# Tiles 0 and 1 pass the up weights block by block, in a new order of the engines up to tile 6

## The chip, the cores and the metric

The kernel runs on the eight cores of one Trainium2 chip. The metric is device time in microseconds, that of the slowest core. A core has TensorE (PE), VectorE (DVE), ScalarE (ACT), GpSimd (POOL) and SyncE (SP), which here only starts transfers. The engines run their own lists of instructions in order and wait for each other by semaphores; nothing is exchanged between cores.

## The reference, cut to what matters

Four conditioned layers follow each other on x of shape (2, 1024, 256). The change touches the first, a gated feed-forward layer with quantised activations and ternary down weights, and the condition's products that later layers use:

```python
scale = cond @ norm_w.T + 1.0
h = x * (scale[:, None, :] * rsqrt(mean(x * x, -1) + EPS))
val, gate = split(h @ up_w.T, 2, axis=-1)         # up_w: 2048 x 256
h = val * gelu(gate)
x = act_quant(h) @ weight_quant(down_w).T + x     # per-row scale; weights -1, 0, 1
```

Behind it come a low-rank adapter whose two weight matrices are made from the condition (16 MB of generator weights, here 16 pieces of 1 MB), an attention block with a gated feed-forward layer, and a normalisation with a bias made from the condition.

## The kernel before

Each core holds one batch's 1024 tokens as eight tiles of 128 and does the first two layers for all of them. The first layer is done tile by tile. x is turned by TensorE (`turn_x`, L1006), scaled and split into a high and a low half (`HH`, `HL`; `split_xt`, L712, and one copy on ScalarE, L559). The up weights come in four blocks of 512 columns, in the order gate, value, gate, value (`RAW`, L326; 512 KB each); ScalarE copies a block to its high half (`up_halves`, L536, `upH`), VectorE subtracts for the low half (L728, `upL`).

I call the product of one tile with one block a unit. It is six matmuls of 512 columns (L1047): high x times high weights, low times high, high times low, each over two halves of the 256 inputs. `up(t, half)` is two units, gate and value, so a tile takes four. Units go round three PSUM banks: unit n waits until the gelu (a gate) or `hidden` (a value) of unit n - 3 has read its bank. ScalarE does `gelu` (L547), VectorE `hidden` (gelu times value, L818) and `quantise` (maximum, scale, rounding, L821 to 833), TensorE turns the quantised tile (`turn_quantised`, L1071), ScalarE copies it (L554), TensorE multiplies by the down weights (`down`, L1081), VectorE adds to x (`x1`, L738). The down weights become ternary in `ternary` (L730), after ScalarE's sum of absolute values (L575) and `sum_down` (L1051).

Between these TensorE does the condition's products: eight columns (`condition`, L1002, two output columns each) and five rows (`condition_rows`, L1021: two from bias rows, three from weights), and the 16 generated pieces (`generate`, L1056), each on 1 MB from a ring of four (L315; a load of piece d waits until piece d - 4 is used). `WARM` counts matmuls on constants at the start.

The order on every engine is written by hand. TensorE: turn tiles 0 to 3, all of tile 0, all of tile 1, the sum, the five rows, the eight columns, a piece, turned tile 0, a piece, down(0), tile 2, and so on; x's second half is turned in tile 2. Up to tile 6 it uses 13 of the 16 pieces. SP: condition, scale weights, x's first half (512 KB), the four blocks, down weights, small weights, bias rows, then the pieces, with x's second half behind the third.

Of the kernel before, what the change touches and what calls it, by code (L numbers as in the profile page):

```python
# [24 lines left out]
P = 128  # L25
W = 512
# [26 lines left out]
GEN_AT = ((0, 0), (1, 1), (1, 1), (1, 1), (1, 2), (2, 2))  # L53
# [10 lines left out]
WARM = (4, 8)  # L64
# [3 lines left out]
XT_BANKS = ((6, 7), (3, 5))  # L68
TURN5_BANKS = (4, 6)
# [58 lines left out]
def build(nc, xT, x, condT, smallW, upT, downT, genT, bddT, wdT, wuT, bduT, bd, bu,  # L128
          qkvT, woT, ghT, outT, outb, rows3, out):
    ctx = ExitStack()  # L130
    with ctx:
# [133 lines left out]
        ld_x = [sem(f"ld_x{i}") for i in range(NC)]  # L265
        xt_mm, ld_brow, hh_made = sem("xt_mm"), sem("ld_brow"), sem("hh_made")
        ld_up = [sem(f"ld_up{i}") for i in range(4)]
# [6 lines left out]
        dsum_made, dsum_mm, down_ready = sem("dsum_made"), sem("dsum_mm"), sem("down_ready")  # L274
        up_high, up_split, xt_split, ms0_made, rs0_made = (sem(n) for n in (
# [32 lines left out]
        def _(sp):  # L308
            def load_x(c):
                sp.dma_start(X[:, 4 * c:4 * c + 4, :], x[:, 4 * c:4 * c + 4, :]).then_inc(ld_x[c], 16)  # L310
# [6 lines left out]
            def load_base():  # L317
                sp.wait_ge(up_split, 4)
                for t_, s_ in ((baseD, wdT), (biasD, bddT), (baseU, wuT), (biasU, bduT)):
                    sp.dma_start(t_[:, :], s_).then_inc(ld_base, 16)  # L320
# [4 lines left out]
            for s in range(4):  # L325
                sp.dma_start(RAW[:, s, :, :], upT[:, :, UPCOL[s]:UPCOL[s] + W]).then_inc(ld_up[s], 16)  # L326
# [29 lines left out]
        def _(gp):  # L356
# [32 lines left out]
            gp.wait_ge(ms0_made, 4)  # L389
            rstd(rs0[:, 0:4], ms0[:, 0:4], 1.0 / D, EPS).then_inc(rs0_made, 1)  # L390

            gp.wait_ge(vec_mm, 1)
            gp.wait_ge(bc_mm, 1)
            nc.gpsimd.memset(QT[:, :, :, RANK:SLOT].bitcast(F32), 0.0).then_inc(qt_zeros, 1)
            gp.wait_ge(ms0_made, NT)
            rstd(rs0[:, 4:8], ms0[:, 4:8], 1.0 / D, EPS).then_inc(rs0_made, 1)
            gp.wait_ge(xt_split, NC)
# [60 lines left out]
        def _(act):  # L458
            def mean_squares(c):
                act.wait_ge(ld_x[c], 16)  # L460
                for t in range(4 * c, 4 * c + 4):
# [74 lines left out]
            def up_halves(s):  # L536
                act.wait_ge(ld_up[s], 16)
                c = UPCOL[s]
                nc.scalar.activation(upH[:, :, c:c + W], RAW[:, s, :, :], ACT.Copy).then_inc(up_high, 1)  # L539

            def gelu(t, half):
                u = 2 * t + half
                act.wait_ge(rs0_made, t // 4 + 1)
# [3 lines left out]
                nc.scalar.activation(HID[:, t % 2, half * W:(half + 1) * W], PS[:, (2 * u) % 3, :],  # L547
                                     ACT.Gelu, scale=rs0[:, t:t + 1]).then_inc(gelu_made, 1)

            def turned_quantised(v):  # L550
                act.wait_ge(qt_mm, v + 1)
                if v >= 2:
# [989 lines left out]
```

## Time and profile before

| | us |
|---|---|
| median of 3 runs (223.43 to 223.98) | 223.6 |
| the profiled execution | 223.81 |
| its span on the slowest core (core 4) | 221.8 |
| spans of cores 0 to 7 | 218.5, 216.2, 219.7, 219.0, 221.8, 215.6, 217.9, 218.3 |
| busy on core 4: TensorE, VectorE, ScalarE, GpSimd | 196.5, 135.7, 106.9, 56.2 |

The span runs from the first to the last instruction of a core; the execution's time holds 2.0 us more. In a timeline a row gives start, duration, engine, line, operation, output and inputs with their shape and how many instructions are merged; brackets tell idle time of the engine ahead of it and what ended it. TensorE's rows overlap a little, so the distance between starts is the better price. The granted clock is 1.00 at 2.4 GHz and 0.50 at 1.2 GHz.

### The profile page before, as it was taken

What the parts mean: (1) busy time and instruction counts of PE and PEld (TensorE: products, weight loads), DVE (VectorE), ACT (ScalarE), POOL (GpSimd) and SP (SyncE); (2) the same over time, 40 slices, a digit from 0 to 9 for tenths busy, and PEclk for the clock granted to TensorE, in tenths of its full rate; (3) what the DMA queues carried; (4) which work ended last, traced back from release to release, by engine and by line L of the source; (5) the groups of instructions that cost most, each with busy time, mean ns of one, the idle gap of its engine ahead of it and who ended that gap; (6) DMA issues with size and microseconds to landing.
All of it is one profiled execution on the core that took longest, in us unless ns stands there. A gap on an engine that the chain in (4) does not pass through costs nothing.

```text
span 221.8 us, 3953 instructions; the slowest of 8 cores (215.6 to 221.8 us)
## 1 busy us (share of the span) xinstructions
PE 196.5 (89%) x1551; PEld 143.2 (65%) x1551; DVE 135.7 (61%) x266; ACT 106.9 (48%) x217; POOL 56.2 (25%) x59
## 2 busy tenths in 40 slices
PE   6719989999999999998898998989989898989990
PEld 6616777676766676686687656665545454569990
DVE  2235859249547484499567899898989001155544
ACT  2138423224312233256576648687677999432110
POOL 1002000002300040274052380059999400010003
PEclk9967995999999999999999999999999999999998
DMA  4999995888775999100000296000000000000001
GB/s 61 176 245 266 284 378 192 292 241 285 235 204 207 349 325 405 58 0 0 0 3 0 47 326 247 0 0 3 1 3 0 3 0 3 0 0 3 0 0 47
DMA packets 7109, 27.11 MB, mean 122 GB/s; under 512 B 946, under 2 KB 2164, under 8 KB 4788
## 3 DMA queue, kind: packets, MB, share of 16 engines
q1 hardware_dynamic: 7092, 26.88, 38.8%
q8 instruction: 12, 0.20, 0.4%
q14 instruction: 5, 0.04, 0.0%
HBM read 26.61 MB, written 0.26 MB: 121 GB/s over the span
## 4 chain that ended last, share of the span: by engine, by line
PE 59%; DVE 18%; DMA 8%; ACT 6%; SPq 4%; issue 3%; POOL 1%; POOLq 0%; DVEq 0%
PE PS L1047 14%; DVE NM L914 9%; PE PS L990 8%; DMA downRaw<-in_downT 8%; PE PS L1067 7%; PE PS L1290 6%; PE PS L1468 5%; PE PS L1219 4%; PE PS L1424 3%; PE PS L1088 3%; ACT PT L657 3%; SPq L326 3%; PE PS L1078 1%; PE PS L1002 1%; DVE st L824 1%
## 5 line engine op out<-in xcount | busy, mean ns | idle before, releaser
L914 DVE TENSOR_REDUCE NM<-PS 128x1 f32<-128x512 f32 (+1 forms) x64 | 40.6, 683 | 4.3 <-PE PS L1219 3.8
L657 ACT ACTIVATE PT<-PS 128x512 f32<-128x512 f32 x64 | 33.5, 640 | 4.5 <-PE PS L1290 4.1
L1047 PE MATMUL PS<-upH,HH 128*128 128x512 f32 x64 | 22.1, 428 | 6.5 <-ACT upH L539 5.4
L547 ACT ACTIVATE HID<-PS,st 128x512 f32<-128x512 f32 x16 | 10.9, 687 | 30.9 <-PE PS L1047 24.2
L371 POOL TENSOR_SCALAR st<-st 128x4 f32<-128x4 f32 (+2 forms) x8 | 1.5, 193 | 88.8 <-ACT junk L464 32.3
L818 DVE SCALAR_TENSOR_TENSOR HID<-PS,st,HID 128x512 f32<-128x512 f32 x16 | 11.9, 747 | 18.5 <-PE PS L1047 18.5
L1047 PE MATMUL PS<-upH,HL 128*128 128x512 f32 x64 | 20.4, 401 | 0.0
L1047 PE MATMUL PS<-upL,HH 128*128 128x512 f32 x64 | 20.2, 398 | 0.0
L1290 PE MATMUL PS<-PT,VS 128*32 128x256 f32 x256 | 18.4, 387 | 1.5 <-ACT PT L657 1.1
L1219 PE MATMUL PS<-KS,QS 64*128 64x256 f32 (+1 forms) x96 | 15.6, 374 | 4.5 <-DVE NM L914 3.7
L1047 PEld LDWEIGHTS PS<-upH,HH 128*128 128x128 f32 x64 | 11.3, 197 | 11.2 <-issue 7.7
L1067 PE MATMUL PS<-ring,cond 128*32 128x256 f32 x256 | 17.6, 408 | 0.0
L1219 PEld LDWEIGHTS PS<-KS,QS 64*128 64x128 f32 x96 | 8.3, 184 | 13.1 <-issue 11.1
L1424 PE MATMUL PS<-QS,KS 64*128 64x256 f32 x128 | 13.7, 298 | 1.3 <-ACT QS L634 0.8
L1047 PEld LDWEIGHTS PS<-upH,HL 128*128 128x128 f32 x64 | 12.4, 194 | 3.0
L1047 PEld LDWEIGHTS PS<-upL,HH 128*128 128x128 f32 x64 | 12.3, 192 | 2.9
L1424 PEld LDWEIGHTS PS<-QS,KS 64*128 64x128 f32 x128 | 10.5, 185 | 5.1 <-ACT PT L657 2.5
L554 ACT ACTIVATE QTS<-PS 128x1024 bf16<-128x1024 bf16 x8 | 8.2, 1023 | 9.4 <-PE PS L1078 9.4
L1067 PEld LDWEIGHTS PS<-ring,cond 128*32 128x32 f32 x256 | 7.4, 115 | 6.4 <-issue 2.9
L1290 PEld LDWEIGHTS PS<-PT,VS 128*32 128x32 f32 x256 | 6.2, 108 | 6.7 <-ACT PT L657 2.6
L530 ACT ACTIVATE KS<-PS 128x512 fp32r<-128x512 f32 x15 | 8.3, 595 | 4.4 <-PE PS L1184 4.3
L386 POOL TENSOR_TENSOR X<-X,buB 128x512 f32<-128x512 f32 (+1 forms) x3 | 4.9, 1649 | 21.6 <-PE PS L1107 19.8
(205 smaller groups left out, 412.1 us busy)
## 6 DMA issues: line engine op xcount, KB each, us to landing
ring<-in_genT SPq DMA_DIRECT2D x16, 1024.0 KB, 7.2
RAW<-in_upT SPq DMA_DIRECT2D x4, 512.0 KB, 13.1
ghRaw<-in_ghT SPq DMA_DIRECT2D x4, 512.0 KB, 7.1
X<-in_x SPq DMA_DIRECT2D x2, 512.0 KB, 15.4
downRaw<-in_downT SPq DMA_DIRECT2D x1, 1024.0 KB, 17.0
ooRaw<-in_outT SPq DMA_DIRECT2D x1, 1024.0 KB, 9.9
qkvRaw<-in_qkvT SPq DMA_DIRECT2D x1, 768.0 KB, 8.8
smallSB<-in_smallW SPq DMA_DIRECT2D x1, 448.0 KB, 18.7
```

Source lines behind the costliest of these rows:

```text
L530: nc.scalar.activation((QS if kind == "Q" else KS)[:, p:p + pairs, tokens], PS[:, bank, :].rearrange("p (a n) -> p a n", a=pairs), ACT.Cop ...
L547: nc.scalar.activation(HID[:, t % 2, half * W:(half + 1) * W], PS[:, (2 * u) % 3, :], ACT.Gelu, scale=rs0[:, t:t + 1]).then_inc(gelu_made, 1)
L657: nc.scalar.activation(PT[:, e % PTS, :], PS[:, exp_bank(e), :], ACT.Exp, scale=0.25).then_inc(exp_made, 1)
L818: nc.vector.scalar_tensor_tensor(h, PS[:, (2 * u + 1) % 3, :], rs0[:, t:t + 1], h, ALU.mult, ALU.mult).then_inc(hid_made, 1)
L914: nc.vector.tensor_reduce(dst, src, AX.X, ALU.max, negate=True).then_inc(s1_read[bank], 1)
L990: mm = nc.tensor.matmul(dst, stationary[a], moving[b_], start=(first and n == 0), stop=(last and n == 2))
L1047: mm = nc.tensor.matmul(PS[:, n % 3, :], (HH, HL)[a][c][:, k, cols], (upH, upL)[b_][:, k, w:w + W], start=(a, b_, k) == (0, 0, 0), stop=(b ...
L1067: mm = nc.tensor.matmul(PS[32 * j:32 * j + 32, 4 + d // PIECES, 0:D], cond2[:, 32 * e:32 * e + 32], ring[:, d % RING, first:first + D], st ...
L1219: mm = nc.tensor.matmul(PS[:, unit_bank(n + j), cols], QS[rows, p, P * a:P * a + P], KS[rows, p, keys], start=True, stop=True)
L1290: mm = nc.tensor.matmul(PS[32 * h:32 * h + 32, 7, 0:OWN], VS[:, kt, 4 * g + h, :], PT[:, (4 * J + h) % PTS, OWN * kk:OWN * kk + OWN], star ...
L1424: mm = nc.tensor.matmul(PS[:, exp_bank(e + j), OWN * kk:OWN * kk + OWN], KS[rows, p, P * kt:P * kt + P], QS[rows, p, :], start=True, stop= ...
L1468: mm = nc.tensor.matmul(PS[:, 5 + f % 3, OWN * vg:OWN * vg + OWN], (ghH, ghL)[a][:, k, ws], (A5H, A5L)[b_][:, k, :], start=(a, b_, k) == ( ...
```

## The change

The first transfers become smaller: x's first half comes as two parts of two tiles, the first block as its two halves; the second x part stands behind block 1, x's second half behind the first piece. Tiles 0 and 1 go through block 0, then both through block 1, then 2, then 3 (`UP_UNITS`). Squares, reciprocal roots, turning and splitting of x follow in three parts (two tiles, two tiles, four tiles). The matmuls on constants go from 12 to 8, all but two of them ahead of the first columns.

Quantising of tiles 0 and 1 comes after the four `hidden` of both, the ternary weights after hidden(2,0). The sum, the turned tile 0 and `down(0)` move behind tile 2 and the first half of tile 3. The eight columns are issued in pairs between pieces and products behind up(3,0), and VectorE's copy of them (`vec_ready`) stands between hidden(2,1) and quantise(2). The five rows move to tiles 4 and 5, in two banks that change, each with its own copy on ScalarE. x's second half is turned behind up(3,1). Up to tile 6, 12 pieces are used instead of 13; the piece left out follows in tile 6. GpSimd's zeroing of `QT` waits for all five rows. In the diff functions that are only cut to parts (`x_high`, `split_xt`, `row_copy`, `condition_row`) are left out; `up_unit` is `up` for one unit, with waits for single halves of block 0.

```diff
-GEN_AT = ((0, 0), (1, 1), (1, 1), (1, 1), (1, 2), (2, 2))
+TILE_HALVES = ((0, 0), (1, 0), (0, 1), (1, 1)) + tuple((t, half) for t in range(2, 8) for half in range(2))
+UP_UNITS = (((0, 0, 0), (1, 0, 0), (0, 0, 1), (1, 0, 1), (0, 1, 0), (1, 1, 0), (0, 1, 1), (1, 1, 1))
+            + tuple((t, half, vg) for t in range(2, 8) for half in range(2) for vg in range(2)))
...
-WARM = (4, 8)
+WARM = (6, 0, 2, 0)
...
         def _(sp):
-            def load_x(c):
-                sp.dma_start(X[:, 4 * c:4 * c + 4, :], x[:, 4 * c:4 * c + 4, :]).then_inc(ld_x[c], 16)
+            def load_x(part):
+                first, last = ((0, 2), (2, 4), (4, 8))[part]
+                sp.dma_start(X[:, first:last, :], x[:, first:last, :]).then_inc(ld_x[part], 16)
 
...
             sp.dma_start(cond1[:, :], condT).then_inc(ld_cond, 16)
             sp.dma_start(smallSB[:, 0:D], smallW[:, 0:D]).then_inc(ld_scale, 16)
             load_x(0)
-            for s in range(4):
-                sp.dma_start(RAW[:, s, :, :], upT[:, :, UPCOL[s]:UPCOL[s] + W]).then_inc(ld_up[s], 16)
+            for k in range(KD):
+                sp.dma_start(RAW[:, 0, k, :], upT[:, k, UPCOL[0]:UPCOL[0] + W]).then_inc(ld_up[k], 16)
+            for s in range(1, 4):
+                sp.dma_start(RAW[:, s, :, :], upT[:, :, UPCOL[s]:UPCOL[s] + W]).then_inc(ld_up[s + 1], 16)
+                if s == 1:
+                    load_x(1)
             sp.dma_start(downRaw[:, :, :], downT).then_inc(ld_down, 16)
             sp.dma_start(smallSB[:, D:], smallW[:, D:]).then_inc(ld_small, 16)
             for n, t_ in enumerate((bu, outb)):
                 sp.dma_start(ROWS[0:1, D * n:D * n + D], t_).then_inc(ld_brow, 16)
             for d in range(2 * PIECES):
                 load_gen(d)
-                if d == 2:
-                    load_x(1)
+                if d == 0:
+                    load_x(2)
                 if d == 6:
                     load_base()
                 if d == 9:
...
             act.wait_ge(scale_ready, 1)
-            act.wait_ge(xt_mm, KD)
-            nc.scalar.activation(HH[0][:, 1, :], PS[:, XT_BANKS[0][1], :], ACT.Copy,
-                                 scale=VEC[:, 1:2]).then_inc(hh_made, 1)
+            x_high(0)
             up_halves(0)
+            mean_squares(0)
+            gelu(0, 0)
             up_halves(1)
-            mean_squares(0)
+            gelu(1, 0)
             up_halves(2)
             up_halves(3)
-            for t in range(6):
+            x_high(1)
+            mean_squares(1)
+            gelu(0, 1)
+            gelu(1, 1)
+            for t in range(2, 6):
                 gelu(t, 0)
-                if t == 1:
-                    act.wait_ge(bc_mm, 1)
-                    for t_, bank, half in ((alphaA, 6, 0), (alphaF, 6, 1), (l3add, 7, 0), (buB, 7, 1), (outbB, 4, 1)):
-                        nc.scalar.activation(t_[:, :], PS[:, bank, D * half:D * half + D], ACT.Copy).then_inc(bc_read, 1)
-                gelu(t, 1)
-                if t == 0:
+                if t == 2:
                     act.wait_ge(ld_down, 16)
                     nc.scalar.activation(dwn[:, :, :], downRaw[:, :, :], ACT.Abs, accum_out=dsum).then_inc(dsum_made, 1)
+                if t == 3:
+                    turned_quantised(1)
+                if t == 4:
+                    row_copy(0)
+                if t == 5:
+                    row_copy(3)
+                    row_copy(4)
+                gelu(t, 1)
+                if t == 4:
+                    row_copy(1)
+                    row_copy(2)
                 if t == 5:
                     x1_high(0)
-                if t >= 1:
-                    turned_quantised(t - 1)
-                if t == 2:
-                    mean_squares(1)
+                turned_quantised(0 if t == 2 else t - 1)
+                if t == 3:
+                    mean_squares(2)
...
 
-            for t in range(6):
-                hidden(t, 0)
+            split_xt(0)
+            up_low(0)
+            up_low(1)
+            hidden(0, 0)
+            up_low(2)
+            hidden(1, 0)
+            up_low(3)
+            split_xt(1)
+            hidden(0, 1)
+            hidden(1, 1)
+            quantise(0)
+            quantise(1)
+            hidden(2, 0)
+            ternary()
+            for t in range(2):
+                nc.vector.tensor_scalar(deq[:, t:t + 1], amax[:, t:t + 1], dmean, None, ALU.mult).then_inc(deq_made, 1)
+            for t in range(2, 6):
+                if t > 2:
+                    hidden(t, 0)
+                if t == 3:
+                    x1(0)
+                if t == 5:
+                    x1(3)
+                    down_weights()
                 hidden(t, 1)
-                quantise(t)
-                if t >= 1:
-                    x1(t - 1)
-                if t == 1:
+                if t == VEC_TILE:
                     dve.wait_ge(vec_mm, 1)
                     nc.vector.tensor_copy(VEC[:, 2:10], PS[:, 5, 4:20:2]).then_inc(vec_ready, 1)
-                if t == 2:
-                    split_xt(1)
+                if t == 3:
+                    split_xt(2)
+                quantise(t)
+                if t >= 3:
+                    x1((1, 2, 4)[t - 3])
                 if t == 4:
                     dve.wait_ge(ld_base, 64)
                     nc.vector.scalar_tensor_tensor(baseD[:, :], biasD[:, :], 0.1, baseD[:, :], ALU.mult, ALU.add)
                     link(nc.vector.scalar_tensor_tensor(baseU[:, :], biasU[:, :], 0.1, baseU[:, :], ALU.mult, ALU.add))
-                    down_weights()
...
+            def up_unit(t, half, vg):
+                c, cols = t // 4, slice(P * (t % 4), P * (t % 4) + P)
+                n, w = UP_UNITS.index((t, half, vg)), UPCOL[2 * half + vg]
+                pe.wait_ge(xt_split, (1, 1, 2, 2, 3, 3, 3, 3)[t])
+                if n >= 3:
+                    before = UP_UNITS[n - 3]
+                    pe.wait_ge((gelu_made, hid_made)[before[2]], TILE_HALVES.index(before[:2]) + 1)
+                if t == 0 and n > 0:
+                    pe.wait_ge(up_high, 2 * half + vg + 2)
+                for a, b_ in ((0, 0), (1, 0), (0, 1)):
+                    if t == 0 and b_ and n > 0:
+                        pe.wait_ge(up_split, 2 * half + vg + 2)
+                    for k in range(KD):
+                        if n == 0 and a == 0:
+                            pe.wait_ge((up_high, up_split)[b_], k + 1)
+                        mm = nc.tensor.matmul(PS[:, n % 3, :], (HH, HL)[a][c][:, k, cols], (upH, upL)[b_][:, k, w:w + W],
+                                              start=(a, b_, k) == (0, 0, 0), stop=(b_, k) == (1, KD - 1))
+                mm.then_inc(value_mm if vg else gate_mm, 1)
...
             condition(range(2)).then_inc(scale_mm, 1)
             warm_up(WARM[1])
             turn_x(0)
-            for t in range(6):
+            warm_up(WARM[2])
+            for t, half, vg in UP_UNITS[:6]:
+                up_unit(t, half, vg)
+            turn_x(1)
+            for t, half, vg in UP_UNITS[6:8]:
+                up_unit(t, half, vg)
+            up(2, 0)
+            up(2, 1)
+            sum_down()
+            turn_quantised(0)
+            up(3, 0)
+            condition(range(2, 4))
+            turn_quantised(1)
+            generate_next(1)
+            condition(range(4, 6))
+            generate_next(1)
+            condition(range(6, 8))
+            down(0)
+            condition(range(8, 10)).then_inc(vec_mm, 1)
+            up(3, 1)
+            turn_x(2)
+            turn_quantised(2)
+            generate_next(2)
+            down(1)
+            for t in (4, 5):
                 up(t, 0)
-                if t != 1:
-                    generate_next(GEN_AT[t][0])
+                condition_row((0, 3)[t - 4])
+                if t == 5:
+                    condition_row(4)
+                generate_next(1)
+                if t == 5:
+                    down(3)
+                    generate_next(1)
                 up(t, 1)
-                if t == 1:
-                    sum_down()
-                    condition_rows()
-                    condition(range(2, 10)).then_inc(vec_mm, 1)
-                    generate_next(GEN_AT[t][0])
-                if t == 2:
-                    turn_x(1)
+                if t == 4:
+                    condition_row(1)
+                    condition_row(2)
                 if t == 5:
                     turn_x1(0)
-                if t >= 1:
-                    turn_quantised(t - 1)
+                turn_quantised(t - 1)
                 if t == 5:
                     turn_x1(1)
-                generate_next(GEN_AT[t][1])
-                if t >= 1:
-                    down(t - 1)
+                generate_next(t - 2)
+                down((2, 4)[t - 4])
             up(6, 0)
             turn_quantised(5)
-            generate_next(1)
+            generate_next(2)
             adapter_down(0)
             down(5)
             generate_next(2)
```

## Rows read from the trace of the kernel before

**Rows 1.** First line of the page.

```profile
span 221.8 us, 3953 instructions; the slowest of 8 cores (215.6 to 221.8 us)
```

**Rows 2.** TensorE's timeline, product down(0) on cores 4 and 5: start, duration, engine.

```profile
40.13 1.05 PE L1088 MATMUL PS<-dwn,QTS 128*128 128x256 bf16 x8
33.82 1.05 PE L1088 MATMUL PS<-dwn,QTS 128*128 128x256 bf16 x8
```

**Rows 3.** The same timeline on core 4, start to the row products.

```profile
9.16 1.09 PE L1017 MATMUL PS<-identF,X 128*128 128x128 f32 x8 [0.59 <-DMA X<-in_x]
15.69 1.19 PE L1047 MATMUL PS<-upH,HH 128*128 128x512 f32 x2 [5.43 <-ACT upH L539]
16.68 1.05 PE L1047 MATMUL PS<-upH,HL 128*128 128x512 f32 x2
17.54 1.05 PE L1047 MATMUL PS<-upL,HH 128*128 128x512 f32 x2
...
30.20 1.13 PE L1025 MATMUL PS<-ROWS,ones 1*128 1x256 f32 x4
```

**Rows 4.** The same timeline, steps of tile 2, and tile 6's start.

```profile
43.87 1.07 PE L1067 MATMUL PS<-ring,cond 128*32 128x256 f32 x16
44.87 0.74 PE L1047 MATMUL PS<-upH,HH 128*128 128x512 f32 x2
...
47.77 1.03 PE L1017 MATMUL PS<-identF,X 128*128 128x128 f32 x8
48.64 0.61 PE L1078 MATMUL PS<-identB,QB 128*128 128x128 bf16 x8
...
50.37 1.05 PE L1088 MATMUL PS<-dwn,QTS 128*128 128x256 bf16 x8
...
82.32 0.70 PE L1047 MATMUL PS<-upH,HH 128*128 128x512 f32 x2
```

**Rows 5.** The same timeline on core 5: row products, condition columns.

```profile
26.80 1.13 PE L1025 MATMUL PS<-ROWS,ones 1*128 1x256 f32 x4
...
29.25 1.84 PE L1002 MATMUL PS<-cond,smallSB 64*128 64x2 f32 x16
```

**Rows 6.** Busy time by stretch, core 4 then core 2; clock third from right.

```profile
34.00:36.00 2.00, 2.00 (x13) 1.98 (x17) 1.97 (x5) 0.91 (x3) 0.05 (x1) 0.50 0.79 287
18.00:20.00 2.00, 2.00 (x7) 1.51 (x6) 0.68 (x2) 1.31 (x3) 1.23 (x2) 0.50 1.11 228
```

**Rows 7.** ScalarE's timeline on core 4: block copies, a square, the down weights.

```profile
14.49 1.06 ACT L539 ACTIVATE upH<-RAW 128x1024 fp32r<-128x1024 f32 x1 [3.45 <-DMA RAW<-in_upT]
15.80 1.06 ACT L539 ACTIVATE upH<-RAW 128x1024 fp32r<-128x1024 f32 x1 [0.26 <-DMA RAW<-in_upT]
...
17.16 0.40 ACT L464 ACTIVATE junk<-X 128x256 f32<-128x256 f32 x1
...
20.42 1.06 ACT L539 ACTIVATE upH<-RAW 128x1024 fp32r<-128x1024 f32 x1 [1.02 <-DMA RAW<-in_upT]
...
25.87 1.91 ACT L575 ACTIVATE dwn<-downRaw 128x2048 bf16<-128x2048 f32 x1 [3.23 <-DMA downRaw<-in_downT]
```

**Rows 8.** VectorE's timeline on core 4: quantising, down weights, x's split.

```profile
24.72 1.22 DVE L824 TENSOR_REDUCE st<-HID 128x1 f32<-128x1024 f32 x1
...
27.15 0.69 DVE L830 TENSOR_SCALAR QB<-HID 128x1024 bf16<-128x1024 f32 x1
...
30.70 1.29 DVE L734 TENSOR_SCALAR downRaw<-downRaw,st 128x2048 f32<-128x2048 f32 x1
...
52.38 0.74 DVE L719 TENSOR_SCALAR HH<-PS,VEC 128x512 fp32r<-128x512 f32 x1
```

**Rows 9.** GpSimd's timeline on core 4.

```profile
18.90 1.04 POOL L372 TENSOR_TENSOR st<-st 128x4 f32<-128x4 f32 x1
```

**Rows 10.** The page's parts 5 (gelu) and 6 (pieces: KB, landing).

```profile
L547 ACT ACTIVATE HID<-PS,st 128x512 f32<-128x512 f32 x16 | 10.9, 687 | 30.9 <-PE PS L1047 24.2
ring<-in_genT SPq DMA_DIRECT2D x16, 1024.0 KB, 7.2
```

More of the change, by code:

```diff
@@ L68 @@
 XT_BANKS = ((6, 7), (3, 5))
+XT_SPLITS = 3
+VEC_TILE = 2
+ROW_BANKS = (5, 3, 5, 3, 5)
 TURN5_BANKS = (4, 6)
@@ L264, in build @@
             "ld_cond", "ld_scale", "ld_small", "ld_rows", "ld_w3"))
-        ld_x = [sem(f"ld_x{i}") for i in range(NC)]
+        ld_x = [sem(f"ld_x{i}") for i in range(3)]
         xt_mm, ld_brow, hh_made = sem("xt_mm"), sem("ld_brow"), sem("hh_made")
-        ld_up = [sem(f"ld_up{i}") for i in range(4)]
+        ld_up = [sem(f"ld_up{i}") for i in range(5)]
         ld_down, ld_qkv, ld_base, ld_wo, ld_oo = (sem(n) for n in ("ld_down", "ld_qkv", "ld_base", "ld_wo", "ld_oo"))
@@ L458, in _, with mean_squares @@
         def _(act):
-            def mean_squares(c):
-                act.wait_ge(ld_x[c], 16)
-                for t in range(4 * c, 4 * c + 4):
+            def mean_squares(part):
+                act.wait_ge(ld_x[part], 16)
+                for t in ((0, 1), (2, 3), (4, 5, 6, 7))[part]:
                     if t >= 2:
@@ L813, in hidden @@
             def hidden(t, half):
-                u = 2 * t + half
+                u = TILE_HALVES.index((t, half))
                 h = HID[:, t % 2, half * W:(half + 1) * W]
@@ L817, in hidden @@
                 dve.wait_ge(value_mm, u + 1)
[L818 removed]
+                nc.vector.scalar_tensor_tensor(h, PS[:, UP_UNITS.index((t, half, 1)) % 3, :], rs0[:, t:t + 1], h,
                                                ALU.mult, ALU.mult).then_inc(hid_made, 1)
@@ L996, in warm_up @@
                 for _ in range(count):
-                    nc.tensor.matmul(PS[:, 7, 0:P], ones[:, :], ones[:, :], start=True, stop=True)
+                    nc.tensor.matmul(PS[:, 5, 0:P], ones[:, :], ones[:, :], start=True, stop=True)
             def condition(columns):
+                if 2 in columns:
+                    pe.wait_ge(ld_small, 16)
                 for n in columns:
@@ L1004, in condition, with turn_x @@
                 return mm
[L1006 to L1009 removed]
+            def turn_x(part):
+                pe.wait_ge(ld_x[part], 16)
+                if part == 0:
                     pe.wait_ge(consts_made, 1)
[L1011 to L1019 removed]
@@ L1021, in condition_rows @@
-            def condition_rows():
-                pe.wait_ge(ld_brow, 32)
-                for n, bank in enumerate((7, 4)):
-                    nc.tensor.matmul(PS[:, bank, D:2 * D], ones[0:1, :], ROWS[0:1, D * n:D * n + D], start=True, stop=True)
-                pe.wait_ge(condB_made, 1)
-                pe.wait_ge(ld_small, 16)
-                for n in range(3):
-                    mm = nc.tensor.matmul(PS[:, 6 + n // 2, D * (n % 2):D * (n % 2) + D], condB[:, :],
-                                          smallSB[:, 10 * P + D * n:10 * P + D * n + D], start=True, stop=True)
-                mm.then_inc(bc_mm, 1)
+                if part == 1:
+                    pe.wait_ge(xt_split, 1)
@@ new lines, in turn_x @@
+                if part == 2:
+                    pe.wait_ge(dsum_read, 1)
+                    pe.wait_ge(vec_ready, 1)
+                tiles = 4 if part == 2 else 2
+                for k in range(KD):
+                    for i in range(tiles):
+                        bank, col = (XT_BANKS[1][k], P * i) if part == 2 else (XT_BANKS[0][k], OWN * part + P * i)
+                        mm = nc.tensor.transpose(PS[:, bank, col:col + P],
+                                                 X[:, 2 * part + i, P * k:P * k + P], identF[:, :])
+                    if part == 2 or k == 1:
+                        mm.then_inc(xt_mm, 1)
@@ new lines, in condition_row @@
+            def condition_row(n):
+                if n == 0:
+                    pe.wait_ge(condB_made, 1)
+                    pe.wait_ge(xt_split, XT_SPLITS)
+                if n == 3:
+                    pe.wait_ge(ld_brow, 32)
+                if n >= 2:
+                    pe.wait_ge(bc_read, n - 1)
+                if n < 3:
+                    stationary, moving = condB[:, :], smallSB[:, 10 * P + D * n:10 * P + D * n + D]
+                else:
+                    stationary, moving = ones[0:1, :], ROWS[0:1, D * (n - 3):D * (n - 3) + D]
+                nc.tensor.matmul(PS[:, ROW_BANKS[n], 0:D], stationary, moving,
+                                 start=True, stop=True).then_inc(bc_mm, 1)
@@ new lines, in up_unit @@
+            def up_unit(t, half, vg):
[10 more added lines that the diff above has]
+                        pe.wait_ge(up_split, 2 * half + vg + 2)
+                    for k in range(KD):
+                        if n == 0 and a == 0:
[3 more added lines that the diff above has]
+                mm.then_inc(value_mm if vg else gate_mm, 1)
```

115 lines of the change are left out of this document (57 added, 58 removed).

## Prediction

> **What bounds the kernel now.** I read the views in this order: spans of the cores, TensorE's timeline up to tile 6, the same on another core, granted clock, then ScalarE, VectorE and the queue of transfers. The profiled execution took 223.81 us; its slowest core, core 4, spans 221.8, so 2.0 us lie around the span. The median of the runs shown is 223.6, 0.2 lower, which changes nothing below. The fastest core, core 5, spans 215.6 [rows 1]. The reader should see first that the 6.2 us between them are there before a fifth of the span is over: product down(0) starts at 40.13 on core 4 and at 33.82 on core 5, 6.31 apart [rows 2]. Span minus that start is 181.7 on core 4 and 181.8 on core 5. So what is won or lost before tile 2 goes through to the end one for one, and the slow core sets the time.
>
> Core 4 loses it at two places. First, its first products start at 15.69, 5.4 us after the turned x, because block 0 of the up weights (a 512 KB transfer) comes at 14.49; blocks 1 and 3 come at 15.80 and 20.42 [rows 3, 7]. Second, from the row products at 30.20 to down(0) it needs 9.93 us, core 5 from 26.80 only 7.02 for the same list [rows 2, 3, 5]: the granted clock of core 4 is 0.50 there, the 1.2 GHz level [rows 6]. Between and behind these TensorE runs without idle time: it is the bound up to tile 6, whose first half starts at 82.32 [rows 4].
>
> **The change, start.** I walk core 4. Up to the last block the queue carries the same 2,624 KB as before (condition 64, x 512, up 2,048), so block 3 should still land at 20.4. In front the order is finer. 576 KB had landed when x was turned at 9.16, so the first half of block 0 (now the bytes 320 to 576 KB) is there by 9.2. The second half ends at 832 KB, between 576 KB at 9.2 and 1,088 KB at 14.5: I take the middle, 11.8, and keep both ends. Block 1 ends at 1,344 KB, between 14.5 and 15.8: 15.1 [rows 3, 7].
>
> The half copy on ScalarE costs half of 1.06, so block 0 is ready at 12.4 and its low half 0.6 later. TensorE has been idle and is at the low clock: two matmuls take 0.86 (16.68 to 17.54), a unit of six 2.6; at the high clock half a tile, two units, takes 2.90, a unit 1.45 [rows 3, 4]. Unit 0 ends at 14.5, unit 1 (tile 1 against the same block, the new order) at 17.1. On ScalarE a wait is added: gelu(0,0) stands ahead of the copy of block 1. Its scale needs two squares (0.4 each [rows 7]) and a power on GpSimd (1.04, with a step ahead of it 1.3 [rows 9]): 13.2, 14.5; unit 0 is done then too, the gelu (0.7 [rows 10]) at 15.2, block 1 is copied by 16.3 and its low half ready at 17.5 (a copy and its low half are 1.06 and 1.2). Block 1 lands at 15.1, so the wait shows nowhere; TensorE reaches unit 2 at 17.1 and needs the low half only in its last third. Had block 1 been there at 12.4, the wait would cost ScalarE 2.8 us.
>
> Unit 2 at mixed clock ends at 19.0, units 3, 4, 5 at 20.4, 21.9, 23.3, four transposes of the next x tiles (half of 0.87 [rows 4]) at 23.7, unit 6 at 25.2. Block 3's halves are ready at 21.5 and 22.7, in time by some 2 us. Unit 7 needs bank space from gelu(0,1), which now stands behind the x copy and two squares: 23.7 + 0.4 + 0.8 + 0.7 = 25.6, a wait of 0.4. Unit 7 ends at 27.1; before, the same eight units ended at 30.0, 0.2 ahead of the 30.20 row. **Gain 2.9.** If the second half of block 0 lands at 14.5 instead of 11.8 everything behind it moves by 2.7, less what the slack of unit 2's clock and of block 3 gives back: gain 0.9. At 9.2 block 1 becomes the limit and the gain is about 3.5.
>
> A rule speaks against the smaller transfers. Block 1 landed 1.31 us behind block 0 [rows 7]: 512 KB, with nothing that looks like a fixed fee, as the queue overlaps transfers. The Trainium skill, DMA: Bandwidth & Descriptors, section Bandwidth, tells to batch transfers to 1 MiB or more, and its section Anatomy of one DMA fits a fixed 2.0 us to each (on GpSimd's path, not this one); by it two more transfers ahead of block 3 would cost 4 us (an estimate), and the sum would be some 2 us worse. From the rows I take nothing, with the 1.31 of a whole block per added transfer as the other end: block 3 then 2.6 later, 0.6 past its slack.
>
> **The middle.** VectorE now does hidden(1,1) after unit 7 (27.8), then both quantisations (24.72 to 27.84, 3.1 each [rows 8]) to 34.0, hidden(2,0) 34.7. Unit 12 needs that one. TensorE finishes units 8 to 11 at 32.9, then the sum of the down weights (ScalarE's pass of 1.91 over them [rows 7] starts after gelu(2,0), itself held until the first quantisation at 30.9: 33.6) and the turning of tile 0, together 0.75: so it waits about 1 us in two places where it did not before. up(3,0) to 37.6; then the eight condition columns (1.84 on core 5 [rows 5]), two generated pieces (1.0 each), a turning (0.55), down(0) (0.8 to 1.05 [rows 4]): 5.3, to 42.9. down(0)'s weights are ready at 38.8 (34.7, three passes of at most 1.29 [rows 8] and two small steps), in time. Spreading the columns in pairs between full-width work is meant to hold the clock; I cost it at nothing beyond the 1.84, with core 4's low-clock price, 2.9 (9.93 less 7.02), as the other end.
>
> The second added wait is on VectorE: after hidden(2,1) it waits for the last columns. Behind it stand quantise(2), hidden(3,0), x1(0), hidden(3,1) and the split of x's second half: 43.0 + 3.1 + 0.7 + 0.5 + 0.7 + 2.9 (four operations of 0.74, overlapping a little [rows 8]) = 50.9. up(4,0) needs that split. TensorE has up(3,1) 2.9, transposes 0.9, turning 0.55, two pieces 2.0, down(1) 1.0: 50.3, so 0.6 of waiting.
>
> From 50.9 to tile 6: four halves 11.6, eight pieces 8.0, two turnings 1.1, three down products 2.4, five row products (26.80 to 29.25, 2.45 [rows 5]), two turnings of x1 0.9: 26.4, so 77.3 instead of 82.32, **5.0 earlier**. One piece (1.0) that was done before tile 6 is now behind it and is given back: 4.0. GpSimd's zeroing of QT, moved behind the row products, and SP's base weights have users tens of us later; cost nothing. The pieces' loads do come closer: the last load follows the twelfth piece near 76.5, lands in 7.2 [rows 10], near 84, and TensorE reaches the last pieces near 85: hidden by about 1 us; without that cover each us late costs a us.
>
> Sum: 223.8 - 4.0 = **219.8**.
>
> **Rivals.** (A) The finer transfers free core 4 of its late start and it begins like core 5. Then at most the 3.4 by which core 5 stands ahead at the row products (26.80 to 30.20 [rows 3, 5]) comes off too: 216.4. For it: nothing in the bytes makes core 4 late, only when they come. Against: contention for the same bytes stays. (B) Blocks come late all the same: second half of block 0 at 14.5, start gain 0.9 for 2.9: 221.8. The rule of the Trainium skill's DMA page told above would, as an estimate, end here too. (C) The clock falls a second time: TensorE waits around 31 to 35, just ahead of narrow products, as core 4 did before its low stretch. Plus 2.9: 222.7, and the change has not done what it says. (D) Slower: TensorE's clock does not rise during the eight first units, because they now start early and thin, waiting for halves. Core 2 still shows 0.50 from 18 to 20 with TensorE busy throughout [rows 6]. If units 2 to 7 run at 2.6 instead of 1.45, the walk comes to about 32.6 instead of 27.1 (the waits and the mixed unit 2 absorb 1.4 of 6.9): 5.5 later, 225.3. It decides from four of the six units on (four times 1.15 is over 4.0). Against: core 4 came back to the high clock within about four units.
>
> **How the numbers follow.** Forecast 219.8: 0.43; A 0.20; B 0.15; C 0.12; D 0.10. A measurement of this kernel can tell some 0.3% from no change, 222.9 to 224.3. Faster: forecast, A, B and a little of C, 0.81; same: most of C, 0.09; slower: D, 0.10. The range goes from 216.0, just below A, to 223.5, past C; D is left out, and the uncertain costs above (second half 9.2 to 14.5, clock 0 to 2.9) lie in it.
>
> **What would show it.** First products at or before 12.5 on the slowest core, and the eighth unit ending near 27.1; granted clock at 1.0 between 33 and 43; idle TensorE ahead of unit 12, released by VectorE's hidden(2,0), and ahead of up(4,0), released by the split; up(6,0) near 77.3; the rest of the slowest core's span, some 139.5 us behind that start, longer by a piece. The prediction is wrong if the last stretch does not follow one for one, if block 3 lands after 23, or if the clock falls where I have it high.

## The result, and the profile after

The changed kernel takes 225.75 us (median of 8 runs, 224.13 to 227.53), the kernel before 223.54 us beside it: ratio 1.0094, interval 1.0055 to 1.0133. It is 0.9% slower, and the forecast of 219.8 us was wrong. A kernel's us are the median of all its runs, while the ratios, by which kernels are compared, leave out runs in which one die had a lower clock or which took over 1.5% more than the fastest. The profiled execution took 224.69 us; three lines of the view of the cores (span, granted clock):

```profile
core 0: 222.9 us, clock 0.979
...
core 4: 216.6 us, clock 0.996
core 5: 221.2 us, clock 0.975
```

Core 0 is the slowest in this execution; the mean of the eight spans is 220.3 us, against 218.4 before. Core 0 reached tile 6 when the walk had it there. TensorE's timeline on it (start, duration, engine, line, operation; in brackets the idle time ahead and what ended it):

```profile
9.14 1.22 PE L1129 MATMUL PS<-upH,HH 128*128 128x512 f32 x2 [1.11 <-DVE HL L762]
...
30.89 0.70 PE L1129 MATMUL PS<-upH,HH 128*128 128x512 f32 x2 [0.76 <-ACT HID L569]
...
33.78 0.70 PE L1129 MATMUL PS<-upH,HH 128*128 128x512 f32 x2 [0.17 <-DVE HID L868]
...
50.45 0.74 PE L1129 MATMUL PS<-upH,HH 128*128 128x512 f32 x2 [0.89 <-DVE HL L762]
...
77.50 0.71 PE L1129 MATMUL PS<-upH,HH 128*128 128x512 f32 x2
```

These are the first product, the last unit of tile 2 (it waits 0.76 us), unit 12, up(4,0) and up(6,0): 77.50, forecast 77.3, where core 4 before had 82.32 [rows 4]. That the two numbers meet is in part luck: the eighth unit ended 1.2 us earlier than walked, and the way from there to up(6,0) took 1.4 us longer (51.6 against 50.2). The loss comes behind it. The same timeline, the last four pieces, up(6,1) and the adapter's second product:

```profile
80.89 1.07 PE L1153 MATMUL PS<-ring,cond 128*32 128x256 f32 x16
82.44 1.07 PE L1153 MATMUL PS<-ring,cond 128*32 128x256 f32 x16 [0.48 <-DMA ring<-in_genT]
...
85.91 1.07 PE L1153 MATMUL PS<-ring,cond 128*32 128x256 f32 x16
89.27 1.07 PE L1153 MATMUL PS<-ring,cond 128*32 128x256 f32 x16 [2.29 <-DMA ring<-in_genT]
90.27 0.92 PE L1129 MATMUL PS<-upH,HH 128*128 128x512 f32 x2
...
94.70 0.28 PE L1061 MATMUL PS<-wuH,RH 128*128 128x256 f32 x1
```

TensorE waits 2.29 us for the last piece, and up(6,1) then takes 4.43 us (90.27 to 94.70) where a half tile takes 2.90 [rows 3, 4]. With 0.48 here and 0.23 at the end of tile 5 the waits for pieces come to 3.0 us. Busy time by stretch on core 0 (TensorE busy, its granted clock, share of the DMA engines in use, GB/s) shows why:

```profile
10.00:12.00 2.00, 2.00 (x6) 0.50 0.81 67
12.00:14.00 2.00, 1.53 (x7) 0.96 0.83 118
14.00:20.00 6.00, 4.58 (x17) 1.00 1.04 329
20.00:40.00 20.00, 18.17 (x114) 1.00 0.80 252
40.00:60.00 20.00, 19.11 (x154) 1.00 0.77 255
60.00:86.00 26.00, 25.29 (x250) 1.00 0.89 294
...
88.00:90.00 2.00, 0.73 (x16) 1.00 0.92 273
90.00:92.00 2.00, 2.00 (x13) 0.66 0.95 199
92.00:94.00 2.00, 2.00 (x7) 0.50 0.04 13
```

On this core the granted clock stays at 1.00 from 14 to 90 us, through the narrow columns too, and falls behind the idle stretch, to 0.50, the 1.2 GHz level. The wait alone doesn't decide that: on core 2 of the same execution the clock stays at 1.00 behind a wait of 2.33 us, and up(6,1) takes 2.85 (88.89 to 91.74).

```profile
87.89 1.07 PE L1153 MATMUL PS<-ring,cond 128*32 128x256 f32 x16 [2.33 <-DMA ring<-in_genT]
88.89 0.73 PE L1129 MATMUL PS<-upH,HH 128*128 128x512 f32 x2
...
91.74 0.28 PE L1061 MATMUL PS<-wuH,RH 128*128 128x256 f32 x1
```

Core 7 waits 2.07 us there and keeps the clock too; core 6 waits 2.23 and then loses 1.4 us at 0.50. And on core 0 the DMA engines have a fifth of their time free from 20 to 60 us, while the last transfers are late. The page's part on transfers has the pieces' median landing at 9.2 us (7.2 before [rows 10]):

```profile
ring<-in_genT SPq DMA_DIRECT2D x16, 1024.0 KB, 9.2
```

The view of core 0's transfers, for the stretches around the issues at 74.7, 75.5 and 76.8 (KB, us to landing):

```profile
ring<-in_genT SPq DMA_DIRECT2D x1, 1024.0 KB, 7.7
...
ring<-in_genT SPq DMA_DIRECT2D x1, 1024.0 KB, 9.9
...
ring<-in_genT SPq DMA_DIRECT2D x1, 1024.0 KB, 12.4
```

So they land at 82.4, 85.4 and 89.2, 3.0 and 3.8 us apart: tile 5 uses three pieces in a row, these free three places of the ring within 2.1 us, and the three transfers queue. All eight cores wait for a piece in this execution, 0.2 us (core 4) to 3.3 us (core 7) in all. Waits and low clock together come to 4.5 us on core 0 and to 2.5 us on the mean of the eight. The trace of before had the pattern already, though no core waits for a piece there: its core 4 shows for the second of two transfers issued 0.9 us apart

```profile
ring<-in_genT SPq DMA_DIRECT2D x1, 1024.0 KB, 10.1
```

where the first took 7.2.

### The profile page after: what moved, and what is told of

Same layout as the page of the kernel before. It is cut to its first block, busy times and chain, and to the rows that moved or that the text cites. A ratio compares the mean times of both kernels' runs of the same rounds, so it can differ in the third digit from the quotient of the medians.

```text
span 222.9 us, 3962 instructions; the slowest of 8 cores (216.6 to 222.9 us)
## 1 busy us (share of the span) xinstructions
PE 194.6 (87%) x1543; PEld 139.5 (63%) x1543; DVE 135.8 (61%) x270; ACT 107.5 (48%) x219; POOL 56.7 (25%) x61
## 4 chain that ended last, share of the span: by engine, by line
PE 48%; DVE 24%; DMA 15%; ACT 6%; issue 3%; SPq 2%; POOL 1%; POOLq 0%; DVEq 0%; ACTq 0%
PE PS L1129 11%; DMA ring<-in_genT 9%; DVE NM L985 9%; PE PS L1061 7%; PE PS L1374 6%; DMA RAW<-in_upT 6%; PE PS L1575 5%; PE PS L1303 4%; PE PS L1153 4%; PE PS L1531 3%; ACT PT L693 3%; DVE HID L868 2%; DVE st L874 2%; DVE HID L877 1%; PE PS L1172 1%
## 5 line engine op out<-in xcount | busy, mean ns | idle before, releaser
L382 POOL TENSOR_SCALAR st<-st 128x2 f32<-128x2 f32 (+2 forms) x9 | 1.7, 192 | 103.8 <-ACT junk L476 45.6
L1129 PE MATMUL PS<-upH,HL 128*128 128x512 f32 x64 | 21.0, 412 | 0.0
L1129 PE MATMUL PS<-upL,HH 128*128 128x512 f32 x64 | 20.9, 409 | 0.0
L1153 PE MATMUL PS<-ring,cond 128*32 128x256 f32 x256 | 16.5, 384 | 3.0 <-DMA ring<-in_genT 3.0
L1303 PEld LDWEIGHTS PS<-KS,QS 64*128 64x128 f32 x96 | 8.3, 184 | 13.1 <-issue 11.1
L1129 PEld LDWEIGHTS PS<-upL,HH 128*128 128x128 f32 x64 | 12.5, 197 | 3.7 <-DVE upL L775 0.9
L1268 PE MATMUL PS<-identF,KT 128*128 128x128 f32 x64 | 9.1, 280 | 0.7 <-DVE KT L853 0.7
```

The lines of the kernel that those rows point to most:

```text
L1129: mm = nc.tensor.matmul(PS[:, n % 3, :], (HH, HL)[a][c][:, k, cols], (upH, upL)[b_][:, k, w:w + W], start=(a, b_, k) == (0, 0, 0), stop=(b ...
L1153: mm = nc.tensor.matmul(PS[32 * j:32 * j + 32, 4 + d // PIECES, 0:D], cond2[:, 32 * e:32 * e + 32], ring[:, d % RING, first:first + D], st ...
L1268: mm = nc.tensor.transpose(PS[:, bank, col:col + P], src.rearrange("p h e -> p (h e)").bitcast(F32), identF[:, :])
L1303: mm = nc.tensor.matmul(PS[:, unit_bank(n + j), cols], QS[rows, p, P * a:P * a + P], KS[rows, p, keys], start=True, stop=True)
```

## The experiments

Theory T: the transfers of the pieces may start only when a piece four earlier is used, so they come in a bunch at the end of tile 5, land late, and cost 3.0 us of waiting and some 1.5 us of low clock behind it (core 0's numbers). Rivals: R1, the smaller first transfers cost the time; R2, VectorE's added waits do. "Places" are the slots of the ring. Ratios are to the kernel before, run beside each.

| run | edit | us | ratio (interval) |
|---|---|---|---|
| e1 | last four transfers left out | 222.17 | 0.9986 (0.9947 to 1.0024) |
| e3 | six places | 221.54 | 0.9964 (0.9918 to 1.0009) |
| b | kernel before, six places | 223.79 | 0.9978 (0.9920 to 1.0037) |
| e4 | first transfers undone | 226.81 | 1.0154 (1.0073 to 1.0234) |
| e6 | six places, first transfers undone | 224.77 | 1.0073 (1.0021 to 1.0125) |
| f3 | six places, block 0 whole | 222.85 | 0.9971 (0.9927 to 1.0015) |
| e5 | six places, columns together | 220.84 | 0.9908 (0.9859 to 0.9958) |
| f2 | five places, columns together | 221.91 | 0.9897 (0.9854 to 0.9940) |
| f1 | four places, columns together | 224.37 | 1.0066 (1.0030 to 1.0102) |
| e7 | one piece ahead of up(4,0) | 223.51 | 1.0040 (0.9993 to 1.0087) |
| e8 | the same, six places | 221.63 | 0.9960 (0.9918 to 1.0001) |

**e1, the late transfers left out.**

```diff
             for d in range(2 * PIECES):
-                load_gen(d)
+                if d < 12:
+                    load_gen(d)
```

> The changed kernel without the transfers of the last four pieces of the generated weights (pieces 12 to 15): the products of those pieces run as before on what the ring still holds, so this part of the computation gives other numbers. Theory T (the last transfers come late: about 3.0 us of waiting on TensorE, and about 1.5 us more of low clock in the half tile that follows): both go, 225.75 - 4.5 = 221.2 us, and the half tile up(6,1) takes 2.9 us again. Rival R1 (the smaller first transfers cost the time) and rival R2 (VectorE's added waits cost it): unchanged, 225 to 226 us.

222.17 us: the late waits and the low clock behind them are gone, and the ratio lies clear of the changed kernel's. So the mechanism of T holds, but not its size: the ratio falls by 0.0108, 2.4 us, where T has 4.5, and 221.2 lies below every one of the twelve runs. T counted what core 0 lost. Core 5 of the same execution, span 221.2, waited only 1.1 us, so without the late pieces it would be the slowest, at 220.1, 2.8 below core 0's 222.9.

**e3, six places.** Two more in memory free until tile 6; every transfer stays.

```diff
-RING = 4
+RING = 6
...
-        ring = at("ring", [P, RING, 4 * W], F32, ring_r)
+        ring = [at(f"ring{i}", [P, 4 * W], F32, off) for i, off in enumerate(
+            tuple(ring_r + 8 * KB * i for i in range(4)) + (qkv_r, t1_r + 8 * KB))]
```

> The changed kernel with six places for pieces where there were four (two more in memory that is free until tile 6), so that each transfer can be issued two pieces earlier; nothing else moves. Theory T: the last transfer lands near 82 us, ahead of its use, no wait on TensorE before the last pieces, high clock in up(6,1): 221.2 us (220.5 to 222). R1 and R2: unchanged, 225 to 226 us. If what matters is the rate of the transfers and not when they may start, the last piece still lands behind 86 us and the time stays over 224 us.

221.54 us, within T's range, and the intervals of this run and of the changed kernel don't meet. By the ratios the gain is 0.0130, 2.9 us, again less than T's 4.5. Core 0 of its profile, the timeline of the last four pieces, now in pairs, and two rows of busy time:

```profile
78.47 1.93 PE L1154 MATMUL PS<-ring,cond 128*32 128x256 f32 x32
...
82.81 1.93 PE L1154 MATMUL PS<-ring,cond 128*32 128x256 f32 x32
84.67 0.73 PE L1130 MATMUL PS<-upH,HH 128*128 128x512 f32 x2
...
87.52 0.28 PE L1062 MATMUL PS<-wuH,RH 128*128 128x256 f32 x1
```

```profile
20.00:40.00 20.00, 18.16 (x124) 1.00 1.01 325
40.00:60.00 20.00, 19.11 (x163) 1.00 0.90 304
60.00:86.00 26.00, 26.00 (x249) 1.00 0.70 245
```

No core waits for a piece; up(6,1) takes 2.85 us on every core. The transfers moved into the time that was free from 20 to 60 us, and no byte fewer is carried: what was late was the permission to start.

**b, the kernel before with six places** (the same edit).

> The kernel before with six places for pieces instead of four. Theory T: before, TensorE's own work was the bound and the transfers just in time, so earlier transfers give 0 to 0.7 us: 222.8 to 223.6 us. If late pieces bound the kernel before as well, on the core that ends last: 221 to 222 us, and then the change's own gain is smaller than walked.

No change that can be measured, as T has it: before, TensorE was the bound and the transfers were in time on every core of the trace. The change took that cover away.

**e4 and e6, the first transfers undone**, with four places and with six.

```diff
-                first, last = ((0, 2), (2, 4), (4, 8))[part]
+                first, last = ((0, 4), None, (4, 8))[part]
...
-            for k in range(KD):
-                sp.dma_start(RAW[:, 0, k, :], upT[:, k, UPCOL[0]:UPCOL[0] + W]).then_inc(ld_up[k], 16)
+            sp.dma_start(RAW[:, 0, :, :], upT[:, :, UPCOL[0]:UPCOL[0] + W]).then_inc(ld_up[0], 16)
...
-                if s == 1:
-                    load_x(1)
```

> The changed kernel with the first transfers as before: block 0 of the up weights in one transfer, the first four tiles of x in one. Theory T: the first products start up to 2.7 us later, and since the transfers of the pieces wait for TensorE's own pieces, all moves with it: 226.5 to 228.5 us. R1 (the smaller transfers cost the time): 222 to 224 us. If the finer transfers are worth nothing on the core that ends last: 225.5 to 226 us.

> Six places for pieces, and the first transfers as before (block 0 in one, the first four tiles of x in one). What the finer transfers are worth once the pieces are in time. By the prediction's walk, the whole gain of the start, up to 2.7 us: 224.2 us. By the 1.1 us that the same edit cost with four places: 222.6 us. If they are worth nothing: 221.5 us.

R1 falls: the first transfers as changed, smaller and in another order, are a gain. With six places undoing them costs 0.0109 of 223 us, 2.4 us; with four it costs 0.006, and those intervals overlap. In e6's trace the loss lies on the cores that start late. First products on cores 0 and 2:

```profile
15.37 1.23 PE L1127 MATMUL PS<-upH,HH 128*128 128x512 f32 x2 [4.41 <-ACT upH L551]
...
10.05 1.22 PE L1127 MATMUL PS<-upH,HH 128*128 128x512 f32 x2 [1.64 <-ACT upH L551]
```

Cores 0 and 6 begin near 15.4 and have the longest spans, 221.9 and 222.0; the other six begin by 11.1. In e3 all begin between 7.50 and 9.71, and the latest to go on with the second half of block 0 is core 1, at 12.01.

**f3, block 0 alone in one transfer** (the second part of that diff, on six places).

> Six places for pieces, the columns spread as in the change, x in its finer parts and behind block 1 as in the change, but block 0 of the up weights in one transfer. If the halves of block 0 carry what the finer transfers gave (3.2 us with both undone): 224 to 225 us. If it is carried by x's third and fourth tile standing behind block 1, 256 KB less ahead of block 0: 221.5 us. By the walk's own terms the second half then comes when the whole block comes, about 1 to 1.5 us after where the half would: 222.5 us.

0.9971 against 0.9964 tells nothing apart. In its profile three cores begin near 14 us, as core 0:

```profile
13.87 1.23 PE L1129 MATMUL PS<-upH,HH 128*128 128x512 f32 x2 [4.87 <-ACT upH L553]
```

so a whole block 0 still comes late on some cores, but no loss of time from it can be measured. Against e6, from which f3 differs by x's parts alone, the interval lies just lower (up to 1.0015, from 1.0021): x's parts, the later one behind block 1, carry some of the gain by themselves. What the halves add to it stays open.

**e5, the columns together**, on six places.

```diff
-            condition(range(2, 4))
+            condition(range(2, 10)).then_inc(vec_mm, 1)
             turn_quantised(1)
             generate_next(1)
-            condition(range(4, 6))
             generate_next(1)
-            condition(range(6, 8))
             down(0)
-            condition(range(8, 10)).then_inc(vec_mm, 1)
```

> Six places for pieces as in the run of that name, and the eight last columns of the condition's products in one place again, behind up(3,0), with nothing between them. If spreading them is what holds the granted clock (which stood at 0.73 and 0.84 from 30 to 38 us on cores of the kernel before that had no other trouble): a stretch of 0.50 comes back on most cores and the time rises by 1.5 to 2.9 us, to 223 to 224.5 us. If they may stand together at no cost, as the prediction's sum has it: 221.5 us within 0.7, and the clock stays at 1.00.

220.84 us, and not slower; against e3 the intervals overlap. On seven of e5's eight cores the clock holds behind the columns without the spreading, and the spreading had a price of its own (read below). The stretch with the columns in f2, which has the same order, core 0, columns as above:

```profile
34.00:38.00 4.00, 4.00 (x41) 1.00 0.93 328
```

But it doesn't always hold. On core 6 of e5 and on cores 0, 3 and 7 of f1 the granted clock falls to 0.50 about a microsecond behind the columns, with no idle time between, as here on f1's core 3:

```profile
35.09 1.94 PE L1075 MATMUL PS<-cond,smallSB 64*128 64x2 f32 x16
...
37.52 3.34 PE L1153 MATMUL PS<-ring,cond 128*32 128x256 f32 x32
```

The two pieces take 3.34 us instead of 1.93, and up(4,0) comes 1.6 us later behind the eighth unit than on cores that keep the clock (24.48 against 22.86). That is four of the 24 cores of e5, f1 and f2; with the columns spread it happens on none of the 64 cores in the profiles of the changed kernel, e1, e3, e4, e6, e7, e8 and f3. So the spreading does hold the clock, which its price below has to be set against.

**f2 and f1, the same with five and with four places.**

> The same with five places. Theory T: the last transfer starts one piece earlier, second in its queue and not third, and lands about when it is needed: most of the wait goes and the clock holds, 221.3 us (220.5 to 222). If the bunch of three pieces at the end of tile 5 is what counts, whatever the places: 223 us or more.

> The changed kernel with its four places, and the eight last columns of the condition's products in one place (the run with six places and this edit stands at 220.8, that with six places alone at 221.5). If the last transfers are late because each waits for a piece of TensorE's (the gate), they move ahead with TensorE and the whole 1.7 us between down(0) and up(4,0) goes through: 224.0 us. If the rate of the queue sets the last landing, the wait before the last piece grows by what TensorE gains: 225.7 us.

With five places one wait for a piece is left on the eight cores, on core 1:

```profile
83.78 1.07 PE L1154 MATMUL PS<-ring,cond 128*32 128x256 f32 x16 [0.57 <-DMA ring<-in_genT]
```

so one place more is enough, and at 0.9897 this kernel, like e5, beats the kernel before and the changed one. With four, 224.37 us is nearer to the 224.0 of the gate than to the 225.7 of the rate, but its interval overlaps the changed kernel's, so gate or rate stays open; core 0 waits 1.42 us for its last piece, core 6 2.64.

The price of the spreading is read from f2's core 0: columns, pair of pieces, down(0), up(4,0) on TensorE's timeline; then, on VectorE's, the copy of the columns in f2 and the same copy on core 0 of the changed kernel.

```profile
35.06 1.94 PE L1076 MATMUL PS<-cond,smallSB 64*128 64x2 f32 x16
...
37.48 1.93 PE L1154 MATMUL PS<-ring,cond 128*32 128x256 f32 x32
39.35 1.05 PE L1173 MATMUL PS<-dwn,QTS 128*128 128x256 bf16 x8
...
47.09 0.70 PE L1130 MATMUL PS<-upH,HH 128*128 128x512 f32 x2
```

```profile
37.04 0.17 DVE L913 COPY VEC<-PS 128x8 f32<-128x8 f32 x1
```

```profile
42.48 0.17 DVE L912 COPY VEC<-PS 128x8 f32<-128x8 f32 x1 [3.85 <-PE PS L1075]
```

The last columns come after down(0) when spread, so VectorE stands 3.85 us, x's split is late, and up(4,0) waits its 0.89. From unit 12 to up(4,0) the changed kernel needs 16.67 us (33.78 to 50.45), e3 16.66 on core 0 (31.80 to 48.46), f2 14.97 (32.12 to 47.09): 1.7 us, of which the wait is 0.9. Where the clock falls behind columns that stand together, 1.6 of this 1.7 is lost again. This is the part of R2 that holds; it is no part of what made the kernel slower than forecast by the walk, which had 16.2 there (34.7 to 50.9), but a gain that it left lying.

**e7 and e8, one piece ahead of up(4,0)**, with four places and with six.

```diff
             generate_next(2)
             down(1)
+            generate_next(1)
...
+                if t == 5:
+                    down(3)
+                    generate_next(1)
                 generate_next(1)
-                if t == 5:
-                    down(3)
-                    generate_next(1)
                 up(t, 1)
...
             turn_quantised(5)
-            generate_next(2)
+            generate_next(1)
```

> The changed kernel with its four places, and one piece taken from behind up(6,0) and put ahead of up(4,0), where TensorE waits 0.89 us; in tile 5 down(3) then stands ahead of both pieces. Theory T: that fills 0.89 us, and each later transfer may start a piece earlier, the last near 75.5 instead of 76.8, second in its queue and not third: it lands near 85.5, is needed near 84.5, about 1 us of waiting and the clock kept: 225.75 - 0.9 - 2.1 - 1.5 = 221.3 us, up to 222.5. R1 and R2: at most the 0.9 filled, 224.9 us.

> The same order with six places for pieces. T: the pieces are all in time, so only the 0.89 us ahead of up(4,0) is filled: 221.5 - 0.9 = 220.6 us. If that wait has been hiding another on VectorE that takes its place: 221.5 us.

e7 misses its number: 223.51 us; the ratio falls by 0.0054, 1.2 us, with intervals that overlap, where T has 4.5. The wait before the last piece shrinks, to 1.24 us at most, but others appear at the end of tile 5, on core 7

```profile
76.69 1.07 PE L1153 MATMUL PS<-ring,cond 128*32 128x256 f32 x16 [2.93 <-DMA ring<-in_genT]
```

so another order alone moves the shortage. In e8 up(4,0) starts 24.6 us behind the eighth unit as in e3, with a piece more done, so the 0.89 is filled; 0.4% of time is too little for these intervals, and whether it shows in the end stays open.

## Why the prediction was wrong

**The failed step** is "the last load follows the twelfth piece near 76.5, lands in 7.2 [rows 10], near 84, and TensorE reaches the last pieces near 85: hidden by about 1 us". The issue was at 76.8 and TensorE was there at 86.98; the landing took 12.4 us, not 7.2, for it was the third in its queue. The profile page's median was taken for the worst case, though the longer of a pair stood in the same trace. "Each us late costs a us" was short too on core 0, where the low clock behind the wait took another 1.5, and on core 6. With the pieces in time the kernel is 0.0130 better (e3), 2.9 us: that is what this step cost, somewhat under half of the 6 us between forecast and result. The rest is a second step, told below.

In numbers, on core 0: from up(6,0) to the end of the span it took 222.9 - 77.50 = 145.4 us, where the walk has 140.5 (139.5 and the piece). Waits 0.48 and 2.29, low clock 4.43 - 2.90 = 1.53: 4.3 of the 4.9. The rest is small overlaps and 0.35 in the part behind the adapter's second product.

The other steps:
- *First products by 12.5:* 9.14 on core 0, 10.20 on the latest core; on core 0 the second half of block 0 was there with the first, the early end. On core 5 TensorE waited for it until 13.57, near the late end. *Eighth unit near 27.1:* 25.89 on core 0, 24.50 to 28.31 (core 5) over the cores.
- *Unit 12 and up(4,0) wait:* 1.2 us around unit 12 (0.76, 0.27 and 0.17; walked "about 1"), 0.89 at up(4,0) (walked 0.6).
- *Low clock, rivals C and D:* both false. C: no core shows 0.50 between 19 us and the late pieces, though cores 2 and 3 show 0.81 from 22 to 36 and cores 6 and 7 from 21 to 26; behind the eighth unit it costs cores 2 and 3 some 0.4 us (51.6 to up(6,0), against 51.2). D: core 0 is at 1.00 from 13 us on, the last, core 5, from 19, within its third unit. A (216.4) came about in the start alone: core 0's eighth unit ends at 25.89, ahead of core 5 before, which had its row products at 26.80 [rows 5]; the end took it back. B is false on core 0, though blocks 1 and 2 were not quite in time there: TensorE waits 1.02 and 0.86 us for their copies. It comes close on core 5.
- *Slower, 0.10:* the sign came true by luck, by another mechanism than D. The cover that the walk itself gave 1 us should have been that rival.
- *"I cost it at nothing beyond the 1.84"* for the spread columns: 1.7 us against columns that stand together and keep the clock, by e5 and f2. That the spreading holds the clock came true.

**The second failed step: one core for the kernel.** What is left once the pieces are in time is not the forecast either: e3 has 0.9964, the walk 219.8 / 223.8 = 0.982, some 3 us more. (The profiled execution of e3, 219.87 us with a slowest core of 218.1, was its fastest; its median is 221.54.) The prediction says "the slow core sets the time", and took core 4 of one execution, which had both a late start and a low clock, for it. On the mean of the eight cores up(6,0) starts at 78.7 before and at 76.3 in e3, 2.3 us earlier, where the walk has 5.0. Before, from the sum of the down weights to up(6,0), a core with the clock at 1.00 takes 49.4 us, as core 6:

```profile
28.94 0.28 PE L1054 MATMUL PS<-st,ones 128*128 128x1 f32 x2
...
78.35 0.70 PE L1047 MATMUL PS<-upH,HH 128*128 128x512 f32 x2
```

Core 4 takes 52.3 (30.00 to 82.32), cores 3 and 7 too, cores 0, 1 and 2 take 50.7 to 50.8. From the end of the eighth unit to up(6,0) e3 takes 51.2 on each of its eight cores, with a piece less done. So against core 4 the middle gains 1.1 us, against core 6 it loses 1.8. With the columns together and the clock kept it takes 49.4 (seven cores of e5, all of f2). The mean of the eight spans says the same, taken over all the runs that the ratios use: 217.7 before, 217.3 in e3, 216.1 in f2.

What the low clock of before comes from is narrower now but not settled. With the sum, the five rows and the columns in a row, 0.50 follows on six of eight cores (all but 5 and 6); with the columns alone in one place on four of 24; with the columns spread on none of 64. What the sum and the rows add was not tried by itself.

## What to carry to other kernels

When work on the bounding engine is moved forward, walk the transfers that are gated by that engine with it, transfer by transfer: issue, place in the queue, landing, use; a median landing is no price for the third in a queue. When transfers are late while the DMA engines stand idle earlier, give them more room ahead before anything else is reordered. And walk a typical core beside the slowest: a late start and a long stretch of low clock that meet on one core in one execution are not a gain of every execution.

## What the runs showed of the hardware that was not expected

- Transfers of 1 MB issued close together land one after another, 3.0 and 3.8 us apart (350 and 276 GB/s), so the third took 12.4 us and the first 7.7. The Trainium skill, HBM Reference, section Specifications (TRN2), gives a core about 358 GB/s when both cores of a pair stream, by which 1 MB takes 2.9 us (an estimate); the first gap agrees, the second is longer.
- Behind an idle stretch of about 2 us the granted clock falls on some cores and not on others, and the length doesn't tell which. After 2.29 us a half tile took 4.43 us instead of 2.90 (changed kernel, core 0), after 2.33 us in the same execution 2.85 (core 2), after 2.64 us 2.86 (f1, core 6), after 1.89 us 4.44 (e4, core 5). So such a wait costs its length, or some 1.5 us more.
- The first transfers, finer and in another order, made the kernel faster: undoing both costs 0.0109 with six places. By the rule of the Trainium skill's DMA: Bandwidth & Descriptors that the prediction weighed (sections Bandwidth and Anatomy of one DMA) the finer transfers would have lost. Here the change of both gains, and no run separates what a transfer more costs by itself.
- Sixteen matmuls of two columns in a row, 1.94 us, with TensorE busy before and behind, left the granted clock at 1.00 on 20 of 24 cores; on four it stood at 0.50 for some 3 us soon behind them.
